# Cross-attention in a decoder layer: masks of slots 2 to 9 written by ScalarE, weighted values in two runs of six slots, eight probability buffers

## The diff under test

ScalarE writes the mask term of slots 2 to 9 into PSUM with an activation (Copy with a scale, from the bf16 flags), right after the exponential that empties the bank; TensorE then only waits for it. Slots 0, 1, 10 and 11 keep the mask product. The probability buffers go from six to eight, and the products with the values run in two runs of six slots: slots 0 to 5 at slot 7, slots 6 to 11 at slot 1 of the next step. The transposes of the coming row's normalised h move from slot 4 to slot 5, their copy behind the exponential of slot 5; the last third of the value projection moves from slot 8 to 9, and its copy from slot 9 to 10. The split of the context of the row after next moves from the end of a step to the start of the next one on ScalarE and VectorE. The bias of the maxima and their unused output become bf16.

```diff
-PROBS = 6
+PROBS = 8
+PENDING = 6
+WRITTEN = range(2, 10)
-            biasq = w2("biasq", [T, RB, S2])
+            biasq = w2("biasq", [T, RB, S2], BF16)
-            junk = w2("junk", [T, 2, S2])
+            junk = w2("junk", [T, 2, S2], BF16)
+        def probs(q):
+
+            return q if q < PROBS else q - PENDING
...
-            pe.nop().then_inc(s2["pv_done"], PROBS)
+            pe.nop().then_inc(s2["pv_done"], PENDING)
...
             def mask_scores(t, par, q):
...
+                if q in WRITTEN:
+                    pe.wait_ge(s["cmask"], G * len(LEVELS) + len(WRITTEN) * b + q - WRITTEN[0] + 1)
+                    return
                 pe.wait_ge(s2["exp"], SLOTS * b + q + 2)
...
             def weighted_values(t, par, q):
...
-                    mm = pe.matmul(bank[6][row:row + 2 * HD, cols(hd // HPB)], vaug[par][:, c3, hd], pr[q % PROBS][:, i],
+                    mm = pe.matmul(bank[6][row:row + 2 * HD, cols(hd // HPB)], vaug[par][:, c3, hd], pr[probs(q)][:, i],
...
             def step(t, par, first=False, following=2, slots=range(SLOTS)):   # TensorE
-                    if q % HPB == 1 and q > HPB:
-                        for earlier in range(q - HPB - 1, q - 1):
+                    if q == 5 and following >= 2:
+                        transpose_h(*far)
+                    if q == PENDING + 1:
+                        for earlier in range(PENDING):
                             weighted_values(t, par, earlier)
                     elif q == 1 and not first:
-                        for earlier in range(SLOTS - HPB, SLOTS):
+                        for earlier in range(PENDING, SLOTS):
                             weighted_values(*prev, earlier)
...
-                    if q == 4 and following >= 2:
-                        transpose_h(*far)
                     if q == 5 and following >= 2:
                         project_q(*far)
...
                     if q == 8 and following >= 2:
                         project_v(*far, 1)
+                    if q == 9 and following >= 2:
                         project_v(*far, 2)
...
             def exponentials(t, par, q):
                 act.wait_ge(s2["sc_ps"], done + 1)
-                act.wait_ge(s2["pv_done"], done + 1)
-                nc.scalar.activation(pr[q % PROBS][:]...
+                if q % PENDING >= PROBS - PENDING:
+                    act.wait_ge(s2["pv_done"], done + 1)
+                elif not is_row(t * RB + par, 0):
+                    act.wait_ge(s2["pv_done"], done + 1 - PENDING)
+                nc.scalar.activation(pr[probs(q)][:]...
+            def write_mask(t, par, q):
+                b = t * RB + par
+                if q == WRITTEN[0]:
+                    act.wait_ge(s2["flags"], b + 1)
+                act.wait_ge(s2["exp"], SLOTS * b + q + 2)
+                flags = flagk[:, par, q // HPB, :].unsqueeze(1).broadcast_to([KP, HPB, T])
+                nc.scalar.activation(bank[q % 2][0:KP, 0:GT].rearrange("k (i q) -> k i q", i=HPB), flags, ACT.Copy, scale=-BIG).then_inc(s["cmask"], 1)
...
-            def step(t, par, first=False, following=2, context=True):   # ScalarE
+            def step(t, par, first=False, following=2):
                 for q in range(SLOTS):
+                    if q == 0 and following >= 2 and not first:
+                        high_context(*far)
                     if q == 0 and early >= 2:
                         keep_h(*ahead(t, par, -2))
-                    if q == 9 and following >= 2:
+                    if q == 10 and following >= 2:
                         copy_v(*far, 1)
-                    if q == 9 and context:
-                        high_context(*ahead(t, par, 3))
                     exponentials(t, par, q)
+                    if q == 5 and following >= 2:
+                        copy_h(*far)
+                    if q + 2 in WRITTEN:
+                        write_mask(t, par, q + 2)
...
-                    if q == 4 and following >= 2:
-                        copy_h(*far)
...
                 if following >= 1:                                        # VectorE step
                     maxima(*nxt, range(FIRST_MAXIMA))
+                if following >= 2 and not first:
+                    low_context(*far)
...
                 if norm:
                     scale_row(*coming)
-                    low_context(*coming)
```

More of the change, by code:

```diff
@@ L1440, in _ @@
             step(ROUNDS + 1, 1, following=0)
-            for q in range(SLOTS - HPB, SLOTS):
+            for q in range(PENDING, SLOTS):
                 weighted_values(ROUNDS + 1, 1, q)
@@ L1647, in exponentials @@
                 act.wait_ge(s2["sc_ps"], done + 1)
-                act.wait_ge(s2["pv_done"], done + 1)
-                nc.scalar.activation(pr[q % PROBS][:].rearrange("k i q -> k (i q)"), bank[q % 2][0:KP, 0:GT], ACT.Exp, scale=1.0 / HD ** 0.5).then_inc(s2["exp"], 1)
+                if q % PENDING >= PROBS - PENDING:
+                    act.wait_ge(s2["pv_done"], done + 1)
+                elif not is_row(t * RB + par, 0):
+                    act.wait_ge(s2["pv_done"], done + 1 - PENDING)
+                nc.scalar.activation(pr[probs(q)][:].rearrange("k i q -> k (i q)"), bank[q % 2][0:KP, 0:GT], ACT.Exp, scale=1.0 / HD ** 0.5).then_inc(s2["exp"], 1)
+            def write_mask(t, par, q):
[5 more added lines that the diff above has]
+                nc.scalar.activation(bank[q % 2][0:KP, 0:GT].rearrange("k (i q) -> k i q", i=HPB), flags, ACT.Copy, scale=-BIG).then_inc(s["cmask"], 1)
             def copy_pv(t, par):
                 p = t * RB + par
-                act.wait_ge(s2["pv_done"], SLOTS * (p + 1) + PROBS)
+                act.wait_ge(s2["pv_done"], SLOTS * (p + 1) + PENDING)
                 nc.scalar.copy(pv[:], bank[6][:, 0:GT]).then_inc(s2["pv_sb"], 1)
@@ L1747, in _ @@
             for par in range(RB):
-                step(ROUNDS, par, context=ROUNDS * RB + par + 3 < B)
-            step(ROUNDS + 1, 0, following=1, context=False)
+                step(ROUNDS, par)
+            step(ROUNDS + 1, 0, following=1)
             high_shared(0)
             high_shared(1)
-            step(ROUNDS + 1, 1, following=0, context=False)
+            step(ROUNDS + 1, 1, following=0)
             def silu(g, m):
```

## The computation

```python
Q = split(jnp.einsum('bsd,ed->bse', query, wq))
K = split(jnp.einsum('bsd,ed->bse', key, wk))
V = split(jnp.einsum('bsd,ed->bse', value, wv))
scores = jnp.einsum('bhqd,bhkd->bhqk', Q, K) / np.sqrt(hd)
scores = jnp.where(mask[:, None, :, :] == 1, jnp.float32(-1000000000.0), scores)
attn = jax.nn.softmax(scores, axis=-1)
out = jnp.einsum('bhqk,bhkd->bhqd', attn, V)
out = out.transpose(0, 2, 1, 3).reshape(B, Sq, D)
return jnp.einsum('bsd,ed->bse', out, w_out)
```

## Baseline

| what | value |
|---|---|
| time, median of 3 runs | 1354.52 us (1353.05 to 1355.61) |
| the profiled execution, its own time | 1355.61 us, span 1353.6 us |
| PE busy in the span | 1254.5 us (93%) |
| DVE busy | 897.3 us (66%) |
| ACT busy | 653.3 us (48%) |
| POOL busy | 510.7 us (38%) |
| chain that ended last, share of PE | 51% |
| mean granted TensorE clock | 0.973 |

### One profiled run, no edit

How to read it: one execution, slowest core, us unless ns; L and a number is a source line. 1 busy time by engine, 2 the same in 40 slices (tenths; PEclk the granted TensorE clock), 3 DMA queues, 4 the chain that set the end, 5 groups by cost and what they waited for, 6 DMA issues and landing times.

```text
span 1353.6 us, 34511 instructions
## 1 busy us (share of the span) xinstructions
PE 1254.5 (93%) x11122; PEld 1146.9 (85%) x11122; DVE 897.3 (66%) x2932; ACT 653.3 (48%) x1524; POOL 510.7 (38%) x709
## 2 busy tenths in 40 slices
PE   4899999999998779999999999999999987999994
PEld 4788989889887678999999999999999876888883
DVE  3785674765855457777777777777777676655545
ACT  3443344333333226565565565565565653555530
POOL 2332241331432343244444444444444451333336
PEclk9999999999999889999999999999999998999997
DMA  8499700000000335555555555555555353333359
GB/s 201 108 232 233 164 0 0 0 0 0 0 0 22 77 97 126 148 147 134 136 138 143 144 143 134 137 136 145 143 143 147 74 139 82 99 107 98 105 136 252
DMA packets 131262, 151.39 MB, mean 112 GB/s; under 512 B 41107, under 2 KB 111108, under 8 KB 131156
## 3 DMA queue, kind: packets, MB, share of 16 engines
q1 hardware_dynamic: 124436, 134.55, 40.9%
q0 software_dynamic: 6160, 15.69, 3.5%
q10 hardware_dynamic: 576, 0.07, 0.0%
HBM read 79.27 MB, written 45.82 MB: 92 GB/s over the span
## 4 chain that ended last, share of the span: by engine, by line
PE 51%; DMA 3%; DVE 3%; POOL 2%; issue 1%; SPq 1%; ACT 1%; POOLq 0%; DVEq 0%; ACTq 0%
PE psum L874 9%; PE psum L1123 7%; PE psum L1157 6%; PE psum L1143 6%; PE psum L1292 5%; PE psum L1138 5%; PE psum L1312 3%; PE psum L1092 2%; PE psum L1185 2%; PE psum L1204 1%; PE psum L1171 1%; DMA e_hi<-routed_y 1%; DMA e_lo<-routed_y 1%; PE psum L1283 1%; PE psum L1300 1%
## 5 line engine op out<-in xcount | busy, mean ns | idle before, releaser
L2179 DVE CUSTOM_DVE_ANT_0 junk<-psum,biasq 112x375 f32<-112x375 f32 x512 | 269.8, 543 | 113.1 <-issue 96.7
L1649 ACT ACTIVATE pr<-psum 125x448 f32<-125x448 f32 x384 | 205.3, 545 | 72.6 <-PE psum L1143 64.5
L1143 PE MATMUL psum<-qst,kst 97*125 97x224 f32 x768 | 224.5, 353 | 0.0
L1123 PE MATMUL psum<-kst,qst 96*112 96x376 f32 x512 | 166.4, 351 | 2.8 <-DVE smax L2179 2.7
L1143 PEld LDWEIGHTS psum<-qst,kst 97*125 97x125 f32 x768 | 145.9, 190 | 6.6
L1138 PE MATMUL psum<-flagk,negbig 125*125 125x448 bf16 x384 | 138.9, 362 | 3.6 <-ACT pr L1649 3.2
L716 POOL TENSOR_TENSOR rs<-rs,neg_half 112x1 f32<-112x1 f32 x32 | 18.2, 569 | 268.2 <-DVE rs L2092 268.2
L840 POOL DMA_INDIRECT routed_y<-yb,yrow x61 | 58.7, 962 | 123.4 <-ACT yb L1826 120.8
L1123 PEld LDWEIGHTS psum<-kst,qst 96*112 96x112 f32 x512 | 89.4, 180 | 11.1 <-DVE smax L2179 5.4
L1157 PE MATMUL psum<-pr,vaug 125*32 125x112 f32 x3072 | 94.4, 264 | 0.0
L1157 PEld LDWEIGHTS psum<-pr,vaug 125*32 125x32 f32 x3072 | 70.9, 110 | 15.8 <-issue 6.1
(11 more groups left out here) (319 smaller groups left out, 3518.1 us busy)
## 6 DMA issues: line engine op xcount, KB each, us to landing
kst<-khi SPq DMA_DIRECT2D x64, 376.0 KB, 4.4
routed_h<-in_route_pad SPq DMA_DIRECT2D x6, 3640.0 KB
kst<-klo SPq DMA_DIRECT2D x32, 376.0 KB, 6.1
ctxT<-in_ctxT SPq DMA_DIRECT2D x32, 375.0 KB, 3.5
hblk<-routed_h SPq DMA_DIRECT2D x61, 130.0 KB, 2.1
qst<-qhi SPq DMA_DIRECT2D x128, 56.0 KB, 2.4
stage<-in_e SPq DMA_DIRECT2D x21, 256.0 KB, 3.5
maskq<-in_mask SPq DMA_DIRECT2D x32, 164.1 KB
```

The lines of the kernel that those rows point to most:

```text
L1123: pe.matmul(bank[max_bank(n, par, hd)][0:T, 0:S2E], head(qst[par][0:ROWS], hd), pair(kst[par][0:ROWS], hd // 2), start=True, stop=True).th ...
L1143: mm = pe.matmul(bank[q % 2][0:KP, cols(i, 2 * T)], pair(kst[par], n)[:, cols(q // HPB, KP)], both(qst[par], n), start=False, stop=True, s ...
L1649: nc.scalar.activation(pr[q % PROBS][:].rearrange("k i q -> k (i q)"), bank[q % 2][0:KP, 0:GT], ACT.Exp, scale=1.0 / HD ** 0.5).then_inc(s ...
L2179: nc.vector.tensor_tensor_reduce(out=junk[:, hd % 2, :], in0=bank[max_bank(n, par, hd)][0:T, 0:S2], in1=biasq[:, par, :], scale=1.0, scala ...
```

## On the chip

Change in run time: -0.2%.

The changed kernel took 1351.42 us (median of 20, 1348.96 to 1354.53) against 1354.28 us for the kernel before in the same comparison (median of 20): 2.9 us or 0.2% faster, ratio 0.998 with a 95% interval of 0.9973 to 0.9988. The profiled execution has a span of 1351.0 us and a mean granted clock of 0.966.

A forecast was written before the change was run, and what follows sets the result against it. TensorE was taken as the limit in cross-attention. Savings of 1.65 us a step less 1.4 us of waits leave 0.25 us, about 8 us over 30 full steps: 1346 us, range 1322 to 1368.

The forecast's parts named there:

- Mask price: TensorE's mask products of 448 columns in cross-attention: 0.18 us each, eight moved to ScalarE saving 1.45 us a step.
- One run less: Weighted values on TensorE: one run less saves about 0.2 us a step of starting and ending.
- The waits: TensorE waiting: 0.4 us at slot 5's mask, 0.9 at the query projection, 0.1 near slot 11; 1.4 us a step.
- the 4.2 that were expected: ScalarE's eight mask writes at about 0.53 us: 4.2 us more a step, from 11.0 to some 15.3 us.
- One reading: Score, exponential and mask take about 1.1 us of ScalarE a slot; TensorE's slots 3 to 6 were called shorter.
- 30 full steps: Whole-kernel gain: 0.25 us left a step, taken over 30 full steps, about 8 us.
- The way to the other side: ScalarE's queue falls behind; waits at slots 5, 6 and before 11 total 2.1 us, steps grow 0.45, 1368 us; slower 0.32.

## Looking back

### Why the prediction was right in direction and wrong in size

The prediction said that ScalarE's mask writes and one run of weighted values less would take 1.65 us off a TensorE-bound step, that new waits for ScalarE would give 1.4 us of it back, and that the rest, 0.25 us times 30 steps or about 8 us, would show: 1346 us. Measured were 1351.42 us against 1354.28, a gain of 2.9 us. The direction and the time's range (1322 to 1368 us) held; the gain is about a third of what was forecast.

**The main cause, outright.** The masks on ScalarE are worth a lot, and the rest of the change takes it away. With only the masks of slots 2 to 9 moved, and every other placement left as it was, the kernel took 1329.86 us, 1.75% less than before. The change also moved the transposes of h (the normalised row from which the queries are projected) to slot 5 and their copy behind the exponential of slot 5, and took the run of weighted values out of that slot. TensorE then stood 0.88 us a step at the query projection. With the transposes and copy back in slot 4 and nothing else undone, the changed kernel took 1334.11 us: this one placement cost 17.3 us of 1351.4. The 4.3 us that are left between the two kernels are not in the full steps (17.47 and 17.48 us each); in the two traces, 3.1 us of the difference are in the first and last steps.

**Mask price: right.** A mask product was put at 0.18 us (half of the 0.41 us of a slot would be 0.20), 1.45 us a step. Where TensorE waits for nothing, a mask is worth 0.19 us: the changed kernel and the one that differs from it only by having all masks on TensorE are 1.14 us apart over the six slots 2, 3 and 6 to 9. In slot 8, for example, 1.37 us went from the start of the output projection to the value projection with the mask product (L1147) and 1.17 without:

```profile
814.58 1.12 PE L1194 MATMUL psum<-xwo_sb,onT 128*112 128x256 f32 x4
815.54 0.35 PE L1147 MATMUL psum<-flagk,negbig 125*125 125x448 bf16 x1
815.57 0.54 PE L1152 MATMUL psum<-qst,kst 97*125 97x224 f32 x2
815.95 0.41 PE L880 MATMUL psum<-wxv_hi,chi 128*125 128x256 f32 x2
```

```profile
809.85 1.12 PE L1194 MATMUL psum<-xwo_sb,onT 128*112 128x256 f32 x4
810.62 0.56 PE L1152 MATMUL psum<-qst,kst 97*125 97x224 f32 x2
811.02 0.41 PE L880 MATMUL psum<-wxv_hi,chi 128*125 128x256 f32 x2
```

The kernel before is no measure for this slot, as no run of weighted values stands ahead of its output projection. The masks of slots 4 and 5 gave 0.23 us, with the waits told below set apart, so the eight gave 1.37 us.

**One run less: near in size, but worth nothing beside the masks.** It was put at 0.2 us, without a row for it. Six slots take 1.29 us from start to next start, so two runs are 2.58 us against three times 0.91, 0.15 us less. With all masks on TensorE and h in slot 4, the change's remaining parts took 0.26 us off a step (18.50 to 18.24) and the kernel took 1347.27 us. Beside masks on ScalarE the same parts bring nothing: 17.47 us a step with them and 17.48 without.

**The waits: right in kind and place, and near in size.** Predicted were 0.9 us at the query projection, 0.4 us at the mask of slot 5 and 0.1 us near slot 11. From the last maximum to the projection go 1.04 us against 0.26 before, so 0.78 more; the second score of slot 4 and the first of slot 5 stand 0.45 us apart, while with masks on TensorE the next product follows that score after 0.11, so 0.34 more; near slot 11 nothing was lost. The projection, once started, also takes 0.98 us to the next transposes against 0.88 before, 0.10 more. The sum for a step is -1.37 - 0.26 + 0.78 + 0.34 + 0.10 = -0.41 us, as measured, against -0.25 predicted. ScalarE's busy time rose by 3.3 us a step (11.0 to 14.3) and not by the 4.2 that were expected. One reading was wrong without harm: of TensorE's slots 3 to 6, slot 5 was not shorter than 1.1 us (825.69 to 828.78 before, 3.09 us, of which the run of weighted values is 0.91).

**The cost of the late copy is not ScalarE's load alone.** In the changed kernel with every mask back on TensorE and ScalarE busy 56 us of 100, TensorE still waited 0.57 us a step for that copy, and the kernel took 1363.7 us, 0.8% more than the kernel before. Scores, exponential of slot 5, copy and projection are a chain, and behind the transposes TensorE has only one maximum left ahead of the projection. In the kernel before with the masks on ScalarE and the same late copy, but with its run of four slots of weighted values (0.91 us) still in slot 5, that wait was gone and the time 1338.75 us.

**The step that failed: 30 full steps.** The prediction multiplied the gain of a full step by 30. It took the first step for one of these and put the last two, of 32, at nothing, without a reason. The full steps gained 10.8 us, more than predicted, and the edges gave 8.9 us back. There TensorE has little other work, and a slot costs what ScalarE needs for it: an exponential, a mask and, in the last step, a cast of expert weights, 1.56 us from one exponential to the next (1071.45 to 1073.01). TensorE waits, and its granted clock then shows 0.52 (1072 to 1079 us), the lower level of 1.2 GHz. With the masks of these three steps alone put back on TensorE, the kernel took 1346.44 us, 5.0 us less, and the two edge stretches shrank by 8.2 us. Moving the masks alone, with the old runs and placements, cost only 4.5 us there, so it is the masks together with the rest of the change; which part of the rest was not isolated.

**The way to the other side** that was named, waits of 2.1 us a step and 1368 us, did not come: the waits that were added sum to 1.12 us. The lower end of the stated range, 1322 us, was not worked out from any term.

What stays open: why the remaining parts of the change gain 0.26 us a step only while the masks are on TensorE. The trace shows where it is lost, not why: in the changed kernel with h back in slot 4, 1.50 us go from the transposes ahead of slot 6 to the run of weighted values in slot 7, against 1.25 in the changed kernel, and the weight loads of the maxima wait 0.22 us a step for VectorE; with all masks on TensorE they do not. And with the edge masks on TensorE the last stretch of the kernel, behind the last expert product, was 3 us longer than in the changed kernel (63.3 against 60.2 us), in one trace of each.

### What to carry to other kernels

When work moves from the limiting engine to another, do not stop at the other's busy share: ScalarE was 84% busy in the best kernel here, and TensorE's matmuls were still busy all the time. Follow each chain that goes out to that engine and back, and keep other work of the limiting engine between its two ends; two transposes and a copy placed one slot later cost six times what the whole change gained. Price first and last iterations on their own, since they lack the work that hides the chain.

### What the runs showed of the hardware

- An activation that writes 448 columns of PSUM from bf16 flags in SBUF took 549 ns, an exponential that reads PSUM 540, and exponential and mask together, the mask waiting for the exponential, 1.04 to 1.13 us from one exponential to the next: the mask starts 0.57 to 0.60 us behind its exponential (803.33 to 803.90), the next exponential 0.48 us behind the mask (808.68 to 809.16). The Trainium skill, ScalarE: Activation LUTs, section "What ACT_TABLE_LOAD costs", gives 186 ns plus 0.833 ns an element for immediate scale and bias, which makes an estimate of 559 ns for 448 elements; the trace agrees within 2% for the mask write.
- The granted clock fell in the last step though TensorE stood idle for less than 1 us at a time: pauses of 0.76, 0.56, 0.37 and 0.56 us between short pairs of scores, and a pair of scores behind the next pause, of 0.98 us, takes 0.76 us instead of 0.48 (from 1072.6 us). With only the masks moved, the last step had such pauses too, of 0.57, 0.37, 0.56 and 1.08 us, but the pair of scores behind the last of them still took 0.48 us and the granted clock was 1.00 from 1040 to 1052 us; what decides between the two, these runs do not show. In the first steps of the changed kernel it was at 0.52 from 505 to 515 us, behind an idle wait of 2.9 us, against 0.83 before, behind one of 2.3 us:

```profile
505.00:515.00 10.00, 8.55 (x31) 7.31 (x32) 5.28 (x19) 7.48 (x17) 3.07 (x5) 0.52 0.66 152
```

- The maximum on VectorE took 542 ns with bf16 bias and output against 543 ns with f32: the type changed nothing in its time.
